# A table of places for tile 0's work and the warm-up products after the scan

## The chip, the cores and the metric

The kernel runs on the eight cores of one Trainium2 chip. Four batches are spread over them, two cores to a batch; no core talks to another. The metric is the device time of the slowest core, in microseconds, and the time of a kernel is the median of its runs.

## What is computed

Four layers follow each other on x (4 batches, 512 tokens, 128 features), with a context of 154 tokens. The reference, cut to its order:

```python
x = L0(x, ctx, ...)   # cross attention, 8 heads, then a recurrence over the 512 tokens:
                      #   s = silu(s @ A.T) + u_t ; x = x + states @ Cmat + mod
x = L1(x, ctx)        # cross attention, 16 heads of 8, residual, LayerNorm
x = L2(x, ctx)        # causal self attention (L2S), cross attention (L2X), gelu MLP, each with LayerNorm and residual
x = L3(x, ctx)        # causal cross attention, 16 heads of 64, residual
```

## The kernel before

Each core keeps all 512 tokens of its batch as four blocks of 128 up to L2S's keys. From L2S's queries on it works on its own 256 tokens only, in two tiles of 128: tile 0 (its tokens of the first 256) and tile 1 (of the last 256).

The recurrence ("the scan") is 511 dependent steps of one TensorE product and one Silu on ScalarE. While it runs, the other work of L0's last blocks, of L1 for three blocks and of L2S and L2X for tile 0 is put between its steps. When the last state is there, what is left is called the tail here: for the fourth block L1, and for tile 1 L2S, L2X, the MLP and L3; for tile 0 the MLP and L3. The change is in the tail alone.

`make_plan` (L152) writes one list of steps. Every engine then runs through that list in order and issues its own instructions of each step, so the list is the order of each engine's queue. Engines meet at semaphores alone. A step's names:

- `turn` transposes normalised rows; `project` makes queries or keys; `parts` and `stack` (24 products with a matrix of places) cut the queries in three bf16 parts and lay them out; `max` is one bank of raw scores, which VectorE reduces to a row maximum (L1461); `negmax` and `negmaxT` negate, cut and transpose the maxima (copied at L1199 by ScalarE and L1416 by VectorE); `score` is one bank of scores with its Exp (L1231); `attend` multiplies by the values; `attended_out`, `weigh`, `attendedT` and `back` divide by the sums and project back to the residual, which VectorE adds (L1527).
- `ln` and `norm` are a LayerNorm: three VectorE instructions, one on GpSimd (L851) and the last on VectorE (L1334). `affine` is L1's gain and bias.
- `mlp1`, `mlp2` are the MLP with four Gelu (L1257) between; `project3` makes L3's queries (L1517), `turn3` and `out3` are L3's output. `table` makes ScalarE load a function table ahead of its use (L1244).
- `warm` is a 128x512 bf16 product of constants whose result nobody reads. It keeps TensorE busy.

The banks G0 and G1 carry most small products of both tiles. A step that wants G0 waits until VectorE or ScalarE has copied out whatever the list put into G0 before it. Raw scores alternate between two banks, and so do the scores.

The tail's order before: `main` is tile 1's list, in which `None` marks a pause, a place where the next step waits for another engine. `mixed` (L399) puts one item of `beside` (tile 0's MLP and L3) and one `warm` at each pause, and two `warm` where no item is left. The first 22 items go beside the steps up to L2X's end, the others beside tile 1's MLP and L3:

```python
    beside, now = [item for item in mlp(0) + wide(0) if item], 22
    emit(mixed(main, beside[:now]))
    emit(mixed(mlp(1)[:before_gelu] + [table("Gelu")] + mlp(1)[before_gelu:] + wide(1), beside[now:]))
```

Of the kernel before, what the change touches and what calls it, by code (L numbers as in the profile page):

```python
# [142 lines left out]
class Step:  # L143


    def __init__(self, kind, args, n):
        self.kind, self.args = kind, args
        self.g0, self.g1, self.mx, self.ba, self.nm, self.u, self.f = (n[k] for k in EVENTS[:7])
        self.l, self.a, self.o, self.sp, self.xp, self.ln, self.nz, self.xd = (n[k] for k in EVENTS[7:])


def make_plan():  # L152
# [245 lines left out]
    def mixed(main, rest=()):  # L398

        out, rest = [], list(rest)  # L400
        for item in main:
            if item:
                out.append(item)
            else:
                out += rest[:1] + [warm] * (1 if rest else 2)
                rest = rest[1:]
        return out + rest

    def emit(items):
        for item in items:  # L410
            if item:
                item()
# [67 lines left out]
    main, after_burst = [], False  # L480
# [43 lines left out]
    def mlp(i):  # L524
        return norm("o", i, 1) + [None, turn("mlp", "o", i, 1), later("prebias", "bfc2", "o", i, 1, xd=1), None,
                                  lambda: add("mlp1", i, needs["turned", "mlp", i], g1=1), table("Exp"), None, None,
                                  later("mlp2", i, g0=1), None] + \
            norm("o", i, 1) + [None, turn(L3, "o", i, 1), None, later("prebias", "L3bo", "o", i, 1, xd=1),
                               lambda: project3(i, 0), None, lambda: project3(i, 1), None]

    def wide(i):
        out = run([(L3, i)])
        for half in range(2):
            out += [None, lambda half=half: add("turn3", i, half, count["o"], g0=1), None]
        return out + [later("out3", i, g0=1)]

    def halves(layer, b):
# [18 lines left out]
    main = second(last, "stack") + PAUSE + run([(L1, last)]) + [back(L1, last, 1), None] + \  # L556
        into_self(last, "stack") + PAUSE + halves(L2S, 1) + [back(L2S, 1, 1), None] + front(L2X, 1, 1, "stack") + \
        [later("prebias", "L2Xbo", "o", 1, 1, xd=1)] + [None] + run([(L2X, 1)]) + [back(L2X, 1, 1), None]
    beside, now = [item for item in mlp(0) + wide(0) if item], 22
    emit(mixed(main, beside[:now]))  # L560

    before_gelu = 6
    emit(mixed(mlp(1)[:before_gelu] + [table("Gelu")] + mlp(1)[before_gelu:] + wide(1), beside[now:]))
    return plan, dict(count)


# [1115 lines left out]
```

## Time and profile before

| | us |
|---|---|
| median of 3 runs (lowest, highest) | 516.28 (515.74, 516.73) |
| the profiled execution's own time | 515.12 |
| its span, slowest core (core 6) | 513.0 |
| spans of the eight cores | 510.2 to 513.0 |
| start of the last Silu of the scan on core 6 | 361.9 |
| from there to the end of core 6's span | 151.1 |
| TensorE busy over the span (page) | 458.1 (89%) |
| VectorE, ScalarE, GpSimd busy | 192.1, 158.9, 28.2 |

The profile is one execution on core 6. Times in the rows below count from the start of its span. TensorE's share of busy time has the warm-up products in it, so it does not say how much of the time is needed: that is read stage by stage, from what each stage waits for last. A timeline row that ends in x8 holds eight instructions of one form in a row. PE is TensorE's products, PEld its weight loads, DVE is VectorE, ACT ScalarE, POOL GpSimd.

### The profile page before, as it was taken

The numbers are of one execution on the slowest core, as the hardware profiler recorded it, in microseconds if no ns is written. First come the engines' busy times: TensorE is split into PE (matmuls) and PEld (weight loads), VectorE is DVE, ScalarE is ACT, GpSimd is POOL, SyncE is SP. The second block draws the span as 40 slices with busy tenths as digits, with TensorE's granted clock in tenths as the row PEclk, the third lists the DMA queues.
The fourth block names the chain that finished last, engine by engine and source line by source line (L and its number), as shares of the span: only waits on it lengthen the run. The fifth ranks groups of instructions, "written<-read, shape, count | busy, mean of one in ns | idle before, by whom it ended". The sixth has DMA issues, their size and how long they took to land.

```text
span 513.0 us, 9544 instructions; the slowest of 8 cores (510.2 to 513.0 us)
## 1 busy us (share of the span) xinstructions
PE 458.1 (89%) x3767; PEld 256.2 (50%) x3767; DVE 192.1 (37%) x575; ACT 158.9 (31%) x631; POOL 28.2 (6%) x60
## 2 busy tenths in 40 slices
PE   1388999999999999999999899999777888689987
PEld 0143455554445544445555444565445534348775
DVE  2544155332232521233332245215345772532612
ACT  1012325322343233352225433633240024037020
POOL 2108200000000000000000000000000000000000
PEclk9998999999999999999999999999887998989999
DMA  4493100300100200000200020000100100000000
GB/s 113 94 270 133 48 1 6 73 3 1 31 1 1 64 15 11 22 1 1 51 13 1 3 62 1 1 2 1 32 0 2 31 1 1 1 2 1 0 7 6
DMA packets 24388, 14.23 MB, mean 28 GB/s; under 512 B 20786, under 2 KB 23346, under 8 KB 24082
## 3 DMA queue, kind: packets, MB, share of 16 engines
q1 hardware_dynamic: 24056, 12.89, 9.6%
q10 hardware_dynamic: 288, 0.73, 0.5%
q8 instruction: 31, 0.51, 0.4%
q14 instruction: 13, 0.11, 0.1%
HBM read 10.19 MB, written 3.42 MB: 27 GB/s over the span
## 4 chain that ended last, share of the span: by engine, by line
PE 80%; DVE 10%; ACT 4%; issue 3%; DMA 2%; POOL 1%; DVEq 0%; SPq 0%; POOLq 0%; ACTq 0%
PE bank L867 78%; DVE negmax L1461 2%; DMA residual<-in_x 2%; ACT probs L1231 1%; ACT L1252 1%; PE bank L1102 1%; PE bank L899 1%; POOL rstd L851 1%; PE bank L1117 1%; DVE normed L1334 1%; DVE stats L1320 0%; DVE attended L1477 0%; ACT L1231 0%; DVE parts L1280 0%; DVE L_attendedT L1545 0%
## 5 line engine op out<-in xcount | busy, mean ns | idle before, releaser
L867 PE MATMUL bank<-warm_columns,warm_weights 128*128 128x128 bf16 (+2 forms) x999 | 244.7, 311 | 4.5 <-ACT probs L1231 2.2
L867 PEld LDWEIGHTS bank<-states_and_inputs,params 128*65 128x65 f32 x1022 | 100.5, 135 | 127.0 <-ACT states_and_inputs L1252 117.2
L1252 ACT ACTIVATE states_and_inputs<-bank 64x1 f32<-64x1 f32 x511 | 83.9, 164 | 198.8 <-PE bank L867 198.7
L867 PE MATMUL bank<-states_and_inputs,params 128*65 128x1 f32 x1022 | 140.6, 207 | 0.9 <-ACT states_and_inputs L1252 0.6
L867 PEld LDWEIGHTS bank<-warm_columns,warm_weights 128*128 128x128 bf16 x999 | 89.5, 113 | 15.8 <-issue 8.6
L1461 DVE TENSOR_REDUCE negmax<-bank 128x2 f32<-128x320 f32 (+4 forms) x100 | 53.5, 548 | 70.3 <-PE bank L867 70.1
L1231 ACT ACTIVATE probs<-bank 128x512 f32<-128x512 f32 x64 | 37.0, 596 | 28.2 <-PE bank L867 27.7
L851 POOL TENSOR_TENSOR rstd<-rstd 128x1 f32<-128x1 f32 (+2 forms) x19 | 11.3, 592 | 424.0 <-DVE rstd L1325 424.0
L867 PE MATMUL bank<-L_queries,L_keys 102*128 102x128 bf16 (+4 forms) x224 | 24.2, 253 | 2.5 <-DVE L_queries L1416 1.9
L867 PE MATMUL bank<-L_keys,L_queries 96*128 96x160 bf16 (+2 forms) x96 | 24.8, 332 | 1.8 <-DVE negmax L1461 1.0
L867 PEld LDWEIGHTS bank<-L_queries,L_keys 102*128 102x128 bf16 (+4 forms) x224 | 18.0, 128 | 10.3 <-issue 3.0
L1477 DVE COPY attended<-bank 128x512 f32<-128x512 f32 (+1 forms) x10 | 5.8, 585 | 44.1 <-PE bank L867 44.1
L867 PE MATMUL bank<-consts 128*128 128x512 bf16 (+3 forms) x56 | 18.5, 330 | 0.0
L1416 DVE CAST L_queries<-bank 3x512 bf16<-3x512 f32 (+1 forms) x14 | 9.8, 697 | 15.3 <-PE bank L867 15.2
L867 PEld LDWEIGHTS bank<-L_keys,L_queries 96*128 96x128 bf16 (+1 forms) x96 | 11.2, 134 | 7.6 <-DVE negmax L1461 4.9
L1494 DVE RECIPROCAL reciprocals<-bank 128x16 f32<-128x16 f32 (+2 forms) x20 | 4.3, 217 | 26.8 <-PE bank L867 15.1
L1527 DVE TENSOR_TENSOR residual<-bank,residual 128x128 f32<-128x128 f32 (+1 forms) x10 | 3.2, 318 | 29.1 <-PE bank L867 29.1
L867 PE MATMUL bank<-L2S_queries,L2S_keys 102*128 102x128 bf16 x96 | 9.7, 228 | 2.2 <-DVE L2S_queries L1416 1.6
L1477 DVE COPY L_attended<-bank 128x512 f32<-128x512 f32 x2 | 1.4, 692 | 27.1 <-PE bank L867 27.1
L867 PE MATMUL bank<-normedT_own,params 128*128 128x128 f32 x56 | 9.9, 323 | 1.0 <-DVE residual L1527 0.5
L867 PE MATMUL bank<-consts,negmax_parts 128*6 128x128 bf16 (+2 forms) x98 | 10.0, 232 | 0.8 <-issue 0.4
L867 PE MATMUL bank<-probs,L_values 128*16 128x128 f32 (+1 forms) x192 | 10.5, 309 | 0.0
(170 smaller groups left out, 419.6 us busy)
## 6 DMA issues: line engine op xcount, KB each, us to landing
params<-in_params SPq DMA_DIRECT2D x1, 2125.0 KB, 16.7
parts_dram<-parts SPq DMA_DIRECT2D x10, 192.0 KB, 2.2
params<-in_params SPq DMA_DIRECT2D x1, 1670.0 KB, 11.0
L2S_keys<-parts_dram SPq DMA_DIRECT2D x8, 96.0 KB
parts_dram<-parts SPq DMA_DIRECT2D x3, 240.0 KB, 2.7
consts<-in_consts SPq DMA_DIRECT2D x1, 672.0 KB, 17.5
parts_dram<-parts SPq DMA_DIRECT2D x1, 576.0 KB, 3.2
L_queries<-parts_dram SPq DMA_DIRECT2D x1, 576.0 KB
```

The source lines that it names most:

```text
L851: nc.gpsimd.tensor_tensor(RS[0:p, 1, at:at + n], RS[0:p, 0, at:at + n], RS[0:p, 2, at:at + n], ALU.pow).then_inc(rstd_ready, 1)
L867: return nc.tensor.matmul(out, lhsT, rhs, start=start, stop=stop, skip_group_check=True)
L899: ins = nc.tensor.transpose(G0[:, b * C:(b + 1) * C], rows, ident())
L1102: ins = nc.tensor.transpose(G0[:, p * 128:(p + 1) * 128], OS[side][:, p * C:(p + 1) * C], ident())
L1117: nc.tensor.transpose(G1[:, 0:C], CTK[:, side, :], ident()).then_inc(g1_full, 1)
L1231: nc.scalar.activation(out, SBK[st.u % 2][:, 0:w], ACT.Exp).then_inc(p_ready, 1)
L1252: nc.scalar.activation(ZU[0:S, t:t + 1], SCAN[0:S, t:t + 1], ACT.Silu).then_inc(silu_ready, 1)
L1334: ins = nc.vector.tensor_scalar(out[0:p, first + b, :], src[0:p, first + b, :], MV[0:p, at + b, 0:1], RS[0:p, 1, at + b:at + b + 1], ALU.s ...
L1416: nc.vector.tensor_copy(*negmax_rows(st)).then_inc(g0_free if st.args[-1] else g1_free, 1)
L1461: nc.vector.tensor_reduce(NMX[:, slot, h0:h0 + n_h], MB[i][:, 0:n_h * n].rearrange("p (h n) -> p h n", h=n_h), AXX, ALU.max, negate=True). ...
L1477: nc.vector.tensor_copy(OS[side][:, 0:n], OB[i][:, 0:n]).then_inc(o_free, 1)
L1494: link(nc.vector.reciprocal(REC[:, 0:n], w[:, :, layer.hd]))
```

## The change

A table `TAIL` names, for positions in tile 1's list, how many items of tile 0's list and how many warm-up products follow the item that stands there. Tile 1's list is now one piece, from L1 to L3's output; pauses in it do nothing but count. Tile 0's items keep their own order, as do tile 1's. In the tail 79 warm-up products become 92; every other instruction stays, and none changes its shape. New line numbers are 15 higher below the table.

```diff
--- before.py
+++ after.py
@@ -147,6 +147,18 @@
         self.kind, self.args = kind, args
         self.g0, self.g1, self.mx, self.ba, self.nm, self.u, self.f = (n[k] for k in EVENTS[:7])
         self.l, self.a, self.o, self.sp, self.xp, self.ln, self.nz, self.xd = (n[k] for k in EVENTS[7:])
+
+
+TAIL = {
+    4: (0, 3), 5: (0, 2), 6: (1, 0), 8: (1, 0), 12: (0, 1), 14: (0, 1), 15: (2, 1), 17: (1, 0), 19: (1, 0),
+    23: (1, 1), 25: (0, 1), 27: (0, 1), 28: (1, 0), 33: (2, 0), 34: (1, 1), 36: (0, 1), 39: (0, 2), 40: (0, 2),
+    46: (0, 2), 47: (0, 1), 51: (1, 0), 52: (0, 1), 53: (1, 0), 54: (0, 3), 56: (0, 2), 57: (0, 1), 59: (0, 2),
+    60: (1, 3), 62: (0, 4), 63: (0, 1), 64: (2, 0), 67: (1, 0), 75: (0, 1), 80: (1, 0), 82: (1, 0), 83: (2, 0),
+    91: (0, 1), 92: (0, 1), 95: (0, 1), 108: (0, 3), 109: (0, 1), 110: (0, 3), 122: (0, 1), 125: (0, 2), 126: (0, 3),
+    127: (0, 3), 129: (1, 2), 132: (1, 1), 135: (0, 1), 136: (0, 5), 137: (0, 2), 138: (0, 1), 141: (0, 1),
+    143: (0, 1), 145: (0, 2), 146: (0, 1), 153: (0, 1), 154: (0, 1), 155: (0, 2), 156: (0, 2), 171: (1, 0),
+    173: (0, 4), 176: (1, 0), 180: (1, 1), 182: (1, 0), 185: (1, 0), 190: (1, 0), 194: (1, 2), 198: (1, 0),
+    202: (0, 1), 205: (1, 0), 207: (1, 0), 209: (1, 0), 214: (1, 0), 227: (0, 1), 230: (0, 3)}
 
 
 def make_plan():
@@ -556,11 +568,14 @@
     main = second(last, "stack") + PAUSE + run([(L1, last)]) + [back(L1, last, 1), None] + \
         into_self(last, "stack") + PAUSE + halves(L2S, 1) + [back(L2S, 1, 1), None] + front(L2X, 1, 1, "stack") + \
         [later("prebias", "L2Xbo", "o", 1, 1, xd=1)] + [None] + run([(L2X, 1)]) + [back(L2X, 1, 1), None]
-    beside, now = [item for item in mlp(0) + wide(0) if item], 22
-    emit(mixed(main, beside[:now]))
-
     before_gelu = 6
-    emit(mixed(mlp(1)[:before_gelu] + [table("Gelu")] + mlp(1)[before_gelu:] + wide(1), beside[now:]))
+    main += mlp(1)[:before_gelu] + [table("Gelu")] + mlp(1)[before_gelu:] + wide(1)
+    beside = [item for item in mlp(0) + wide(0) if item]
+    for k, item in enumerate(main):
+        n_beside, n_warm = TAIL.get(k, (0, 0))
+        emit([item] + beside[:n_beside] + [warm] * n_warm)
+        beside = beside[n_beside:]
+    assert not beside
     return plan, dict(count)
```

**VectorE, from L1's residual add in the tail to the second LayerNorm behind it.** L1527 is the add, L1517 writes L3 queries of tile 0, L1320 to L1334 are a LayerNorm of tile 1, L1531 and L1532 L1's gain and bias. Before:

```order
L1527 TENSOR_TENSOR residual<-bank,residual 128x128
L1517 SCALAR_TENSOR_TENSOR L_queries<-bank,scaled_bias 128x4x128
L1320 BN_STATS stats<-residual 128x6
L1323 BN_AGGR mean_var<-stats 128x2
L1325 TENSOR_SCALAR rstd<-mean_var 128x1
L1517 SCALAR_TENSOR_TENSOR L_queries<-bank,scaled_bias 128x4x128
L1334 TENSOR_SCALAR normed<-residual,mean_var,rstd 128x128
L1531 TENSOR_TENSOR residual<-normed,params 128x128
L1532 TENSOR_TENSOR residual<-residual,params 128x128
L1320 BN_STATS stats<-residual 128x6
L1323 BN_AGGR mean_var<-stats 128x2
L1325 TENSOR_SCALAR rstd<-mean_var 128x1
```

and now (each line number is 15 higher):

```order
L1542 TENSOR_TENSOR residual<-bank,residual 128x128
L1335 BN_STATS stats<-residual 128x6
L1338 BN_AGGR mean_var<-stats 128x2
L1340 TENSOR_SCALAR rstd<-mean_var 128x1
L1349 TENSOR_SCALAR normed<-residual,mean_var,rstd 128x128
L1546 TENSOR_TENSOR residual<-normed,params 128x128
L1547 TENSOR_TENSOR residual<-residual,params 128x128
L1335 BN_STATS stats<-residual 128x6
L1338 BN_AGGR mean_var<-stats 128x2
L1340 TENSOR_SCALAR rstd<-mean_var 128x1
L1532 SCALAR_TENSOR_TENSOR L_queries<-bank,scaled_bias 128x4x128
L1349 TENSOR_SCALAR normed<-residual,mean_var,rstd 128x128
```

The first L1517 of tile 0 stood ahead of tile 1's statistics and the second ahead of its first L1334. Now the first stands behind the statistics of the second LayerNorm, and the second behind its L1349, which is the last row shown.

**TensorE, from the end of L2X's products of tile 1 to the transpose for its MLP.** The probs product is L2X's last `attend`, L1102 the `weigh` (L1117 now), L1117 the `attendedT` (L1132 now), `bank<-negmaxT,consts` opens a score of L3 of tile 0. Before:

```order
L867 MATMUL bank<-probs,L2X_values 16x128 x12
L867 MATMUL bank<-warm_columns,warm_weights 128x512 x2
L1102 MATMUL bank<-params,attended 128x128 x4
L867 MATMUL bank<-warm_columns,warm_weights 128x512 x2
L1117 MATMUL bank<-params,attended_tok 128x128
L867 MATMUL bank<-warm_columns,warm_weights 128x512 x2
L867 MATMUL bank<-params,attendedT 128x128
L867 MATMUL bank<-warm_columns,warm_weights 128x512 x2
L867 MATMUL bank<-consts,negmax_parts 128x128
L867 MATMUL bank<-warm_columns,warm_weights 128x512
L867 MATMUL bank<-negmaxT,consts 128x128
L867 MATMUL bank<-consts 128x128
```

and now, up to that `attendedT` and the first product behind it:

```order
L882 MATMUL bank<-probs,L2X_values 16x128 x12
L882 MATMUL bank<-negmaxT,consts 128x128
L882 MATMUL bank<-consts 128x128
L882 MATMUL bank<-L_queries,L_keys_left 64x128 x2
L882 MATMUL bank<-negmaxT,consts 128x128
...
L882 MATMUL bank<-L_queries,L_keys_left 64x128 x2
L1117 MATMUL bank<-params,attended 128x128 x4
L882 MATMUL bank<-warm_columns,warm_weights 128x512 x4
L1132 MATMUL bank<-params,attended_tok 128x128
L882 MATMUL bank<-L_queries,L_keys 128x128
```

L3's scores of tile 0 began behind `back` (params,attendedT); their left part now stands ahead of the `weigh`, and the first full one right behind the `attendedT`. The second and the third follow behind `back`, ahead of the MLP's transpose.

**ScalarE, from L2X's attendedT to the last Exp of tile 0.** L1257 is the Gelu, L1231 the Exp, L1244 a table step. Before:

```order
L1199 ACTIVATE attendedT<-bank 128x128
L1199 ACTIVATE negmaxT<-bank 128x128
L1231 ACTIVATE probs_left<-bank 128x512
L1244 ACT_TABLE_LOAD
L1244 ACTIVATE scaled_bias<-rstd 128x1
L1231 ACT_TABLE_LOAD
L1231 ACTIVATE probs<-bank 128x512
L1257 ACT_TABLE_LOAD
L1257 ACTIVATE mlp_hidden<-bank,params 128x128 x4
L1244 ACT_TABLE_LOAD
L1244 ACTIVATE scaled_bias<-rstd 128x1
L1231 ACTIVATE probs<-bank 128x512 x3
```

and now:

```order
L1246 ACTIVATE probs<-bank 128x512 x4
L1246 ACTIVATE probs_left<-bank 128x512
L1214 ACTIVATE attendedT<-bank 128x128
L1246 ACTIVATE probs<-bank 128x512 x3
L1259 ACT_TABLE_LOAD
L1259 ACTIVATE scaled_bias<-rstd 128x1
L1272 ACTIVATE mlp_hidden<-bank,params 128x128 x4
L1259 ACT_TABLE_LOAD
L1259 ACTIVATE scaled_bias<-rstd 128x1
L1246 ACTIVATE probs<-bank 128x512
L1214 ACTIVATE negmaxT<-bank 128x128
```

The three full Exp stand ahead of the Gelu's table, so four table loads have become two.

## Rows read from the trace of the kernel before

**Rows 1.** The page's chain of work that ended last, shares by engine.
```profile
PE 80%; DVE 10%; ACT 4%; issue 3%; DMA 2%; POOL 1%; DVEq 0%; SPq 0%; POOLq 0%; ACTq 0%
```

**Rows 2.** Windows of core 6: busy PE, PEld, DVE, ACT, POOL; then granted clock, DMA.
```profile
368.00:369.00 1.00, 1.00 (x12) 1.00 (x11) 0.00 (x0) 0.48 (x1) 0.00 (x0) 0.50 0.06 16
362.00:511.00 149.00, 124.24 (x981) 81.57 (x979) 67.53 (x189) 35.76 (x63) 3.85 (x7) 0.93 0.02 6
```

**Rows 3.** Timeline (start us, duration us, engine, line, operation): L1's front.
```profile
366.44 0.40 DVE L1372 TENSOR_SCALAR normedT_own<-bank,params 128x128 f32<-128x128 f32 x1
...
367.00 2.76 PE L867 MATMUL bank<-parts,L_queries 128*96 128x128 bf16 x24 [1.31 <-DVE normedT_own L1372]
...
369.80 0.69 DVE L1389 CAST L_queries<-bank 96x512 bf16<-96x512 f32 x1 [2.95 <-PE bank L867]
...
370.63 1.13 PE L867 MATMUL bank<-normedT_own,params 128*128 128x128 f32 x8 [0.44 <-DVE L_queries L1389]
...
372.36 3.60 DVE L1461 TENSOR_REDUCE negmax<-bank 128x2 f32<-128x320 f32 x8 [1.16 <-PE bank L867]
```

**Rows 4.** Timeline: L1's scores and output, then the way to L2S.
```profile
378.63 0.74 PE L867 MATMUL bank<-L_queries,L_keys 102*64 102x128 bf16 x12 [1.08 <-DVE L_queries L1416]
...
384.32 0.69 DVE L1477 COPY attended<-bank 128x512 f32<-128x512 f32 x1 [5.75 <-PE bank L867]
...
389.17 0.29 DVE L1527 TENSOR_TENSOR residual<-bank,residual 128x128 f32<-128x128 f32 x1 [1.50 <-PE bank L867]
...
392.54 0.29 DVE L1320 BATCH_NORM_STATS2 stats<-residual 128x6 f32<-128x128 f32 x1
...
397.29 0.33 PE L899 MATMUL bank<-params,normed 128*128 128x128 f32 x1 [0.20 <-DVE normed L1334]
```

**Rows 5.** Timeline: L2S's stacking, maxima, first score; L3 maxima of tile 1.
```profile
404.66 1.51 PE L867 MATMUL bank<-parts,L_queries 128*96 128x128 bf16 x24 [0.74 <-issue]
...
408.89 5.14 DVE L1461 TENSOR_REDUCE negmax<-bank 128x1 f32<-128x512 f32 x8
...
416.14 0.40 PE L867 MATMUL bank<-L2S_queries,L2S_keys 102*128 102x128 bf16 x4 [0.79 <-DVE L2S_queries L1416]
...
481.82 5.38 PE L867 MATMUL bank<-L_keys,L_queries 128*128 128x308 f32 x16
```

**Rows 6.** Timeline: L2X's stacking, scores and output.
```profile
443.43 1.51 PE L867 MATMUL bank<-parts,L_queries 128*96 128x128 bf16 x24 [1.17 <-issue]
...
452.68 0.74 PE L867 MATMUL bank<-L2X_queries,L2X_keys 102*64 102x128 bf16 x12 [0.79 <-DVE L2X_queries L1416]
...
457.20 0.69 DVE L1477 COPY attended<-bank 128x512 f32<-128x512 f32 x1 [4.57 <-PE bank L867]
...
460.60 0.29 DVE L1527 TENSOR_TENSOR residual_own<-bank,residual_own 128x128 f32<-128x128 f32 x1 [1.38 <-PE bank L867]
```

**Rows 7.** Timeline: from L2X's end to tile 1's last scores.
```profile
461.32 0.23 PE L867 MATMUL bank<-negmaxT,consts 128*128 128x128 bf16 x1 [0.15 <-ACT negmaxT L1199]
...
463.66 0.39 PE L867 MATMUL bank<-warm_columns,warm_weights 128*128 128x512 bf16 x1
...
463.89 0.27 PE L899 MATMUL bank<-params,normed_own 128*128 128x128 f32 x1
...
464.39 1.28 ACT L1244 ACT_TABLE_LOAD   x1
...
465.69 0.20 ACT L1244 ACTIVATE scaled_bias<-rstd 128x1 f32<-128x1 f32 x1
...
468.31 0.38 PE L867 MATMUL bank<-L_queries,L_keys 128*128 128x128 f32 x2
...
469.80 0.38 PE L867 MATMUL bank<-warm_columns,warm_weights 128*128 128x512 bf16 x1
...
489.23 2.05 PE L867 MATMUL bank<-params,L_attendedT 128*128 128x128 f32 x16 [1.37 <-DVE L_attendedT L1545]
...
491.33 0.22 PE L867 MATMUL bank<-consts,negmax_parts 128*128 128x128 bf16 x1
```

## The prediction

> **What bounds the kernel now.** I read the page's chain first, then the granted clock of the tail, then the tail's timeline stage by stage. The chain [rows 1] is TensorE for 80% and VectorE for 10%: no transfer and no other engine sets the end, so the tail's 151 us are to be read as TensorE's and VectorE's queues. TensorE's 124.24 busy of 149 us [rows 2] would leave 25 us, but its warm-up products and its pipelining are in that number, so I don't use it as a bound. In its place I ask at each stage what tile 1's next step waited for. The reader is to see three things. Twice TensorE or VectorE served a tile 0 item while tile 1's input lay ready [rows 3, 4]. From L2X's end to L3's last scores TensorE is nearly always issuing, so there only less work or better filled waits earlier can help [rows 7]. And the granted clock is 0.93 over the tail: it stands at one of two levels, 2.4 GHz and 1.2 GHz (0.50 in a window of [rows 2]), so the low level held for about 2 x 0.07 x 149 = 21 us.
>
> The scan, which ends at 361.9 us, is not touched; everything before it I cost at nothing. Both kernels issue the same useful instructions in the tail, so every term is one of order or of clock.
>
> **1. L1's front.** TensorE's stacking starts at 367.00, right behind the VectorE copy of tile 0's transpose, which ends at 366.84 and frees G0; tile 1's own parts were ready about 0.4 earlier. That transpose now stands behind. Another 0.3 is three small VectorE instructions of tile 0's LayerNorm ahead of L1's copy, each 0.29 or less by their like in L1 [rows 4]. After the last copy of the queries (369.80 + 0.69 = 370.49) the maxima start only at 372.36: 1.87 later, with `mlp1` of tile 0 (1.13) between [rows 3]. Now `mlp1` stands behind the fourth maximum and only one bias add precedes: 0.45, so 1.4 saved. Together **-2.1**. In exchange a copy and an add of tile 0 (0.4 and 0.3) and the wait behind them go between the maxima, whose eight take 3.60: **+0.8**.
>
> **2. L1's scores and output.** Scores to the copy of the result: 384.32 - 378.63 = 5.69; the same steps in L2X take 457.20 - 452.68 = 4.52 at the high level [rows 4, 6]. The difference of 1.17 is clock and is counted in 8. New between them: three warm-up products at 0.23 (463.66 to 463.89 [rows 7]) and a transpose, partly in waits: **+0.5**. From that copy to the residual add L1 takes 4.85 and L2X 3.40 [rows 4, 6]; L1's had tile 0's second transpose and its copy ahead of its own `attendedT`, which now stand among the scores, and part of the 1.45 is clock: **-1.2**.
>
> **3. From L1's residual to L2S's transpose: the largest stall.** The add ends at 389.46, but tile 1's statistics start at 392.54: VectorE's queue had L3 queries of tile 0 (L1517) ahead, and these waited for `project3`. From the statistics to the transpose it is 4.75 more, 0.5 of it because the second L1517 is ahead of the normalisation [rows 4]. In the new order both stand behind the first LayerNorm, the first in the wait for GpSimd. So 7.83 becomes 0.1 + 4.25 + 0.05 = 4.4: **-3.4**. The second L1517 now stands ahead of L2S's copy; this is 0.35, and is paid out of the next term.
>
> **4. L2S's front.** Six of L3's eight maxima of tile 0 used to share the queues from here on, and a warm-up product waited for one of their banks; now three stand ahead of the stacking, and only one ahead of the parts it waits for. Transpose to stacking was 7.37 [rows 4, 5] and comes to 7.0: -0.4. Stacking to the first of L2S's maxima was 408.89 - 404.66 = 4.23, with the negation of L3's maxima, an L3 bank and four warm-up products in it [rows 5]; now one L3 bank (5.38 / 8 = 0.67) and the own rows: 3.2, so -1.05. **-1.45**.
>
> **5. L2S's scores.** From the last of the eight maxima (408.89 + 5.14 = 414.03) to the first score took 2.1 [rows 5]. Four L3 banks now stand in there: two reductions ahead of the copy of the negated maxima, and two products of 0.67, each waiting for a reduction, ahead of the score. That is +0.9. Three warm-up products stand in a stretch in which TensorE issues without a gap (+0.65), seven around the second half's negation and its first score (+0.6). **+2.1**.
>
> **6. L2S's output and L2X's front.** Warm-up products outlast their waits by one here and there, and the negation of L3's maxima precedes the residual add on VectorE: +0.4 and +0.25. **+0.65**.
>
> **7. From L2X's end.** Before, from the transpose for tile 1's MLP (463.89) to the negated maxima of L3 (491.33) 27.4 us pass [rows 7]. Three full scores of tile 0 (469.80 - 468.31 = 1.49 each, 4.5) have moved ahead of that transpose, eight of eleven warm-up products are gone (1.8), and the wait of 1.37 ahead of `out3` goes, since both halves' transposes now stand among the maxima. TensorE kept busy gives 27.4 - 7.7 = 19.7; I take 19.9. What moved ahead is not free: the left scores (461.32 to 463.66 = 2.34) and one full score outlast the waits for VectorE that they fill, and the second and third fill the LayerNorm's wait and 0.7 more; the transpose comes 2.0 later. 27.4 - 19.9 - 2.0 = **-5.5**. Two of four table loads of ScalarE also go. On the path they show as the Gelu's late start, but TensorE had other work then, so they are inside the 5.5 and worth nothing alone.
>
> A rule against the reading of that: a load takes 1.28 and the next activation starts at 465.69, 0.02 behind its end [rows 7]. The Trainium skill ("ScalarE: Activation LUTs", What ACT_TABLE_LOAD costs) puts 1.38 us of drain on each switch besides; two switches fewer would by that page be 5.3 us of ScalarE time and not 2.6. The row shows no drain, and the sum has none.
>
> **8. The clock.** The 24 stacking products take 2.76 at the low level and 1.51 at the high one [rows 3, 6]; L1's scores lost 1.17. So a low stretch costs about 1.2. Four such stretches lie on the path outside terms 2 and 3 (stacking and scores of L1, L2S's second half, L2X's negation): 4.8 if all went. They follow stretches in which TensorE had little to issue, and 13 more warm-up products (92 for 79) stand largely there. But L2X's maxima still leave TensorE waiting for VectorE, and a warm-up product in a low stretch costs double. I take half: **-2.4**, the bounds being +1.5 and -4.8.
>
> **Sum.** Order: -2.1 + 0.8 + 0.5 - 1.2 - 3.4 - 1.45 + 2.1 + 0.65 - 5.5 = -9.6; with the clock -12.0. The new profiled span should be near 501.0 and its own time 503.1; the profiled execution of before (515.12) lies 1.16 under the median of 516.28, to which I apply the same difference: **504.3 us**. L3's last stage (scores to the end, 491.3 to 513.0) has the same order and stays. Bounds of the unknown: term 7 between -2.0 (only the stalls go, the moved scores pay for themselves) and -7.0; term 5 between 0 and +3; term 3 between -2.5 and -3.8.
>
> **Rivals.**
> (a) The clock does not recover: as many low stretches as now, elsewhere. For it speaks that the gaps behind each chain of small steps stay, against it that warm-up products now fill them to the length of the wait. Term 8 is 0: 506.7 us.
> (b) The moved L3 scores don't fit: tile 1's chain through the MLP is longer than TensorE's work beside it, and term 7 is -2.0. Rows 7 speak against it (TensorE issues without a pause from 461.32 to 469.80); for it, that the Gelu's wait is no longer filled by scores. 507.8 us, with a full clock loss 510.2.
> (c) All low stretches go: 501.9 us.
> (d) Slower: the clock falls in the last 50 us, which TensorE alone bounds. There each microsecond at the low level costs half of one. To eat 12.0 + 1.0 it needs 26 us more at the low level than I expect, a granted clock of the tail below 0.87 instead of 0.93. It would give 517.4 or more. The rows show the fall only behind sparse stretches, and this stage becomes denser, so it is unlikely.
> (e) The table's positions don't meet the steps they are meant for, and items of tile 0 come late. The printed order speaks against this: the counts of warm-up products match the waits. Then of the terms only the front's -2.1 is left: 514.2 us.
>
> **How the numbers follow.** Forecast (clock half recovered, within 1.5 of 504.3) 0.5; (a) 0.17; (b) 0.12; (c) 0.13; (d) 0.03; (e) 0.05. The range goes from (c) to between both ends of (b): 501.6 to 508.8, and leaves (d), (e) and the far end of (b) out. A measurement here can tell about 0.2%, 1.0 us, from no change. Faster by more: 0.95; the same 0.02; slower 0.03.
>
> **What would show it.** Right: L1's maxima within 0.6 of the last copy of its queries; statistics of L1's LayerNorm 0.1 behind the residual add; two table loads of ScalarE fewer in the last 60 us; MLP transpose to L3's negated maxima near 20 us; granted clock of the tail 0.95 or more. Wrong: the transpose for tile 1's MLP more than 3 us later against L2X's last product; waits of TensorE for VectorE among L2S's scores over 3 us; a clock below 0.93.

## The result and the profile after

| | us |
|---|---|
| before, median of 4 runs beside the change (lowest, highest) | 516.46 (515.74, 516.73) |
| changed, median of 4 runs (lowest, highest) | 501.62 (499.56, 502.05) |
| ratio of the runs, 95% interval | 0.9707 (0.9678 to 0.9736) |
| the profiled execution's own time, its span on the slowest core (core 4) | 502.05, 499.9 |
| spans of the eight cores | 496.6 to 499.9 |

The change makes the kernel 2.9% faster, 2.7 us below the forecast of 504.3. The ratio applied to the 516.28 of the table ahead of the prediction gives 501.15, 0.45 below the lower end of the range.

The page's chain of the changed kernel answers to [rows 1]:

```profile
PE 81%; DVE 8%; issue 5%; ACT 4%; DMA 1%; POOL 1%; DVEq 0%; POOLq 0%; ACTq 0%
```

Its shares are those of before: TensorE still sets the end. The gain has to be read stage by stage. The timeline of core 4, in the columns of [rows 3] to [rows 7]; the line numbers are 15 higher, and in the experiments higher again by the lines that an edit adds:

```profile
363.92 0.29 DVE L1542 TENSOR_TENSOR residual<-bank,residual 128x128 f32<-128x128 f32 x1 [4.11 <-PE bank L882]
...
367.20 1.51 PE L882 MATMUL bank<-parts,L_queries 128*96 128x128 bf16 x24 [1.24 <-issue]
...
369.56 0.88 DVE L1476 TENSOR_REDUCE negmax<-bank 128x2 f32<-128x320 f32 x2
...
376.70 0.41 PE L882 MATMUL bank<-L_queries,L_keys 102*64 102x128 bf16 x8 [0.79 <-DVE L_queries L1431]
...
381.55 0.69 DVE L1492 COPY attended<-bank 128x512 f32<-128x512 f32 x1 [1.41 <-PE bank L882]
...
385.04 0.29 DVE L1542 TENSOR_TENSOR residual<-bank,residual 128x128 f32<-128x128 f32 x1 [1.47 <-PE bank L882]
385.46 0.29 DVE L1335 BATCH_NORM_STATS2 stats<-residual 128x6 f32<-128x128 f32 x1
...
389.68 0.33 PE L914 MATMUL bank<-params,normed 128*128 128x128 f32 x1 [1.37 <-DVE normed L1349]
...
400.06 2.58 DVE L1476 TENSOR_REDUCE negmax<-bank 128x1 f32<-128x512 f32 x4 [0.52 <-PE bank L882]
...
408.14 0.39 PE L882 MATMUL bank<-L2S_queries,L2S_keys 102*128 102x128 bf16 x4
...
430.33 0.29 DVE L1542 TENSOR_TENSOR residual_own<-bank,residual_own 128x128 f32<-128x128 f32 x1
...
437.80 2.30 DVE L1476 TENSOR_REDUCE negmax<-bank 128x2 f32<-128x320 f32 x5
...
456.48 0.29 DVE L1542 TENSOR_TENSOR residual_own<-bank,residual_own 128x128 f32<-128x128 f32 x1 [2.23 <-PE bank L882]
...
459.38 0.27 PE L914 MATMUL bank<-params,normed_own 128*128 128x128 f32 x1
...
461.91 1.14 ACT L1272 ACTIVATE mlp_hidden<-bank,params 128x128 f32<-128x128 f32 x4 [0.22 <-PE bank L882]
...
478.25 0.22 PE L882 MATMUL bank<-consts,negmax_parts 128*128 128x128 bf16 x1
```

The reader is to see four things. The 24 stacking products of L1 take 1.51 us and not 2.76 as in [rows 3]: TensorE ran at the high level there. The statistics (385.46) start 0.42 behind the start of the residual add (385.04), where [rows 4] has 392.54 - 389.17 = 3.37. L2S's first score comes 8.08 behind its first maximum; in [rows 5] it is 7.25. From the MLP's transpose to the negated maxima of L3 it is 478.25 - 459.38 = 18.87, where [rows 7] has 27.44.

**A table of stages.** In the trace of every run the same rows of VectorE mark the stages: the residual add behind the scan, the first maximum of L1, of L2S, of L2X and of L3 for tile 1, and the residual adds of L2S, L2X and of the end. The table gives the us between them, as the mean over the eight cores, and the low-clock time: twice the sum of (1 - granted clock) over windows of 1 us from 362 to 496 us, again the mean of eight cores. The two rows in bold are the kernels of the prediction; the others are the experiments below.

| kernel | to L1 max | to L2S max | to L2S add | to L2X max | to L2X add | to L3 max | to end | sum | low us |
|---|---|---|---|---|---|---|---|---|---|
| **before** | 9.22 | 35.38 | 29.61 | 7.47 | 14.86 | 22.05 | 28.09 | 146.7 | 16.6 |
| **changed** | 5.64 | 30.47 | 30.28 | 7.47 | 17.16 | 14.31 | 26.86 | 132.2 | 2.1 |
| e1_old_places | 7.94 | 36.44 | 31.86 | 9.03 | 15.23 | 21.59 | 27.88 | 150.0 | 15.4 |
| e2_old_warm | 6.40 | 31.06 | 29.86 | 7.47 | 18.65 | 16.10 | 27.62 | 137.2 | 9.8 |
| e3_no_warm | 6.79 | 33.12 | 28.67 | 9.18 | 18.65 | 14.09 | 26.87 | 137.4 | 41.4 |
| e4_scores_back | 5.63 | 30.53 | 30.28 | 7.47 | 14.68 | 18.44 | 27.33 | 134.4 | 2.8 |
| e5_two_more_loads | 5.63 | 30.44 | 30.28 | 7.47 | 17.68 | 16.71 | 27.02 | 135.2 | 4.8 |
| e6_project_ahead | 5.64 | 33.23 | 30.56 | 7.47 | 16.84 | 14.31 | 26.87 | 134.9 | 5.1 |
| e7_warm_in_maxima | 5.64 | 30.56 | 30.28 | 7.47 | 17.04 | 14.31 | 27.34 | 132.6 | 1.3 |
| e8_less_warm_in_L2S | 5.64 | 30.65 | 29.19 | 7.67 | 16.67 | 14.31 | 26.87 | 131.0 | 2.2 |
| e9_L3_maxima_later | 5.64 | 30.64 | 30.50 | 7.47 | 16.38 | 14.31 | 26.87 | 131.8 | 5.6 |
| e10_warm_in_waits | 5.63 | 30.63 | 29.19 | 7.67 | 17.59 | 14.31 | 26.87 | 131.9 | 1.7 |
| e11_front_filled | 5.63 | 30.76 | 28.69 | 7.47 | 16.67 | 14.31 | 26.87 | 130.4 | 1.4 |
| e12_changed_again | 5.63 | 30.64 | 30.28 | 7.67 | 17.68 | 14.31 | 26.87 | 133.1 | 3.8 |

Of the changed kernel the stage to L3's maximum is 14.31 or 14.32 on all eight cores, and so are most stages to 0.02 us on cores without a low stretch; the second varies by 0.4. So a larger spread between cores is the clock, and a stage's smallest value is its order. Between the two kernels the sum falls by 14.5. The smallest values of the stages of before (8.15, 34.63, 28.05, 7.46, 13.87, 22.04, 28.08) sum to 142.3, those of the changed kernel (5.63, 30.30, 30.27, 7.47, 16.31, 14.31, 26.86) to 131.2, which is 11.1 less. Not all of that is order, since every core of before had a low stretch somewhere in the second stage, so that even its smallest value, 34.63, holds some. But each part of the stage was passed at the high level by some core: 15.18 from L1's first maximum to its residual add (core 3), 6.67 from there to L2S's transpose (cores 0, 1, 2 and 7) and 11.61 on to L2S's first maximum (all cores), together 33.46. That is 1.2 below 34.63. So some 9.9 of the 14.5 are order and 4.6 are clock.

The table starts at the residual add behind the scan. Where that add stands in a profile differs from run to run: at 363.1 us in the mean over the cores in the changed kernel, at 362.1 in e4, at 364.7 in e6 and at 364.4 in e12. A difference between two medians holds some of this too.

### The profile page after: what moved, and what is told of

Same layout as the page of the kernel before. It is cut to its first block, busy times and chain, and to the rows that moved or that the text cites. A ratio compares the mean times of both kernels' runs of the same rounds, so it can differ in the third digit from the quotient of the medians.

```text
span 499.9 us, 9581 instructions; the slowest of 8 cores (496.6 to 499.9 us)
## 1 busy us (share of the span) xinstructions
PE 452.6 (91%) x3780; PEld 253.3 (51%) x3780; DVE 193.1 (39%) x575; ACT 156.5 (31%) x629; POOL 28.2 (6%) x60
## 4 chain that ended last, share of the span: by engine, by line
PE 81%; DVE 8%; issue 5%; ACT 4%; DMA 1%; POOL 1%; DVEq 0%; POOLq 0%; ACTq 0%
PE bank L882 78%; DVE negmax L1476 2%; ACT L1267 1%; DMA context<-in_context 1%; ACT probs L1246 1%; POOL rstd L866 1%; PE bank L1117 1%; PE bank L914 1%; DVE stats L1335 1%; PE bank L1132 1%; DVE normed L1349 0%; PE bank L1201 0%; ACT L1246 0%; DVE parts L1295 0%; DVE normedT L1387 0%
## 5 line engine op out<-in xcount | busy, mean ns | idle before, releaser
L1246 ACT ACTIVATE probs<-bank 128x512 f32<-128x512 f32 x64 | 37.1, 596 | 30.5 <-PE bank L882 29.8
L882 PE MATMUL bank<-L2S_keys,L2S_queries 96*128 96x512 bf16 x24 | 9.1, 384 | 2.3 <-issue 1.2
L914 PE MATMUL bank<-params,normed 128*128 128x128 f32 x12 | 3.3, 340 | 8.2 <-DVE normed L1349 8.2
L1307 DVE TENSOR_SCALAR L_keys<-bank,params 64x160 f32<-64x160 f32 x16 | 6.1, 383 | 10.3 <-PE bank L882 10.2
```

The costliest lines, as they stand in the source:

```text
L882: return nc.tensor.matmul(out, lhsT, rhs, start=start, stop=stop, skip_group_check=True)
L914: ins = nc.tensor.transpose(G0[:, b * C:(b + 1) * C], rows, ident())
L1246: nc.scalar.activation(out, SBK[st.u % 2][:, 0:w], ACT.Exp).then_inc(p_ready, 1)
L1307: return nc.vector.tensor_scalar(out, in_, scale, bias, ALU.mult, ALU.add)
```

## Experiments

Times are medians beside runs of the kernel before on the same chip; the chips differ by up to 1.5 us, so I compare by the ratio. The changed kernel has 0.9707, and 0.9734 when it was run again (e12). A difference of 0.3%, 1.4 us, between two ratios of different rounds therefore says little, and the stages decide.

**1. Which part of the change holds the clock?** e1_old_places keeps the items of tile 0 where they were, one per pause, and takes only the warm-up products from the table; e2_old_warm does the reverse. `old` holds the places by the rule of `mixed`; the lines that fill it are left out here. e3_no_warm leaves out every warm-up product of the tail.

```diff
-        n_beside, n_warm = TAIL.get(k, (0, 0))
+        n_beside, n_warm = old.get(k, (0, 0))[0], TAIL.get(k, (0, 0))[1]   # e1
+        n_beside, n_warm = TAIL.get(k, (0, 0))[0], old.get(k, (0, 0))[1]   # e2
+        n_beside, n_warm = TAIL.get(k, (0, 0))[0], 0                       # e3
```

> Tile 0's items stand where they stood before (one per pause), only the 92 warm-up products stand as in the changed kernel. Theory A (order and clock add up: the order alone is worth some 10 us, the clock and with it the warm-up products some 4.6): the clock's part comes back alone, about 512 us, low-clock time of the tail from 17 to under 8 us per core; the stalls of the order stay (statistics of L1's LayerNorm 3 us behind the residual add). Theory B (the clock recovers because the order closes the gaps, the warm-up products are worth nothing): 516 to 517 us, low-clock time as before, 14 to 20 us.

Measured 519.34 us, ratio 1.006 (1.0036 to 1.0084); 15.4 us at the low level per core.

> Tile 0's items stand as in the changed kernel, the warm-up products by the old rule (one per pause while an item was left, else two; 79). Theory A: 505 to 506.5 us, the low stretches of the kernel before are largely there (10 us or more per core). Theory B: within 1 us of the changed kernel, 501 to 502.5, low-clock time under 6 us.

Measured 505.40 us, ratio 0.9801 (0.9764 to 0.9838); 9.8 us at the low level.

> Tile 0's items stand as in the changed kernel, all warm-up products of the tail are left out (they compute nothing that is used). Theory A: the clock falls behind every chain of small steps, 30 us or more of the tail at the low level; with the 92 products' own time given back where they outlast a wait (some 3 us) and the low level costing half of what lies on TensorE, 506 to 512 us. Theory B: 499 to 502 us, the clock as in the changed kernel.

Measured 506.89 us, ratio 0.9826 (0.9795 to 0.9858); 41.4 us at the low level.

Theory A has e2 and e3 right and misses e1 by 7 us: the clock's part does not come back alone. Theory B misses all three. Of the 14.5 us of low level that the change removes, the order alone removes 6.8 (16.6 to 9.8, e2), the products at their new places alone 1.2 (e1), both together all 14.5. The products fit the waits of the new order and not those of the old one: there the stages are 3.3 us longer in sum than with the 79 of the old rule, with 1.1, 2.3 and 1.6 us more in the second to the fourth. e2 shows a second thing that is no clock at all. In it, as in the kernel before, 21 warm-up products stand behind L2X's residual add; in the changed kernel 8. The two last stages are 1.79 and 0.76 longer in e2, and equally so on all eight cores. A warm-up product in a row of them takes 0.22 of TensorE's time (five take 1.28 in the timeline under 7), so 13 of them are 2.9 us, and 2.55 show: there TensorE has its own work, and most of their time is paid for. e3 has 39 us more at the low level than the changed kernel, and its stages are only 5.2 us longer in sum: four of them grow by 7.0, and two that keep the high level shrink by 1.8, since no products stand in them. The windows of its core 5, columns as in [rows 2]:

```profile
390.00:399.00 9.00, 5.75 (x29) 4.69 (x30) 6.55 (x23) 0.00 (x0) 1.10 (x2) 0.86 0.09 22
399.00:432.00 33.00, 28.89 (x295) 15.60 (x294) 19.62 (x42) 10.05 (x17) 0.00 (x0) 0.95 0.03 7
433.00:454.00 21.00, 12.97 (x78) 8.61 (x82) 9.44 (x31) 3.26 (x7) 0.55 (x1) 0.51 0.00 1
```

From 433 to 454 the clock is low throughout, but TensorE is busy for 13 of 21 us even so: a low microsecond there costs a fraction, since the small steps wait for VectorE and GpSimd. So all the warm-up products of the tail together are worth 1.2% (0.9826 to 0.9707; 0.9% against e12's 0.9734), and placed by the old rule they are worth nothing in the new order (stages of 137.2 in e2 and 137.4 in e3). The new order without any of them is 1.7% faster than the kernel before with its 79 (e3).

**2. Term 7.** e4_scores_back puts the left and the first three full L3 scores of tile 0 back behind tile 1's last LayerNorm and around its MLP.

```diff
+TAIL.update({171: (0, 0), 176: (0, 0), 180: (1, 1), 182: (0, 0), 184: (1, 0), 185: (0, 0), 188: (1, 0), 189: (2, 0)})
```

> Undoes the move of L3's scores of tile 0 alone: the left ones and one full one stand behind tile 1's last LayerNorm statistics and the MLP transpose, two full ones behind the first MLP products, as before; with the warm-up products around them as in the changed kernel. My term 7 (the moved scores fill waits of VectorE, net 5.5 forecast, 6.6 measured with eight warm-up products fewer and two table loads fewer): 3 to 5 us slower than the changed kernel, 504.5 to 506.5. Rival (the gain of that stretch comes from the fewer warm-up products, and from both halves' transposes standing among the maxima): within 1.5 us of it, 501 to 503. The transpose for tile 1's MLP comes 1.5 to 2 us earlier in either case, and the residual add too.

Measured 503.70 us, ratio 0.9772 (0.9730 to 0.9815). L2X's stage is 14.0 without a low stretch, where the changed kernel has 16.3; the next is 18.44 and not 14.31. So the moved scores bring 4.13 and cost 2.31, net 1.8. By the ratio e4 is 0.65% or 3.3 us above the changed kernel, which is within the 3 to 5 expected, but only 0.4% or 2.0 us above the same kernel in e12. Low stretches near 492 on three cores, at 1.25 each, are a part of the 3.3; how the rest of it comes about is not shown. The gain of the move itself is 1.8.

e5_two_more_loads puts two more table switches ahead of the Gelu's.

```diff
+    more, gelu = [table("Gelu"), table("Exp")], table("Gelu")
+    main[185] = lambda: emit(more + [gelu])
```

> Changed kernel with two more table switches of ScalarE (Gelu, Exp) ahead of its switch to Gelu for tile 1's MLP; each is one load and one activation of 128x1. Reading of the row (a load costs its 1.28 us and nothing besides): the first Gelu starts 2 x (1.28 + 0.2 + 0.02) = 3.0 us later against the MLP transpose, and the program is 1.5 to 3.0 us slower than the changed kernel (503 to 504.7), since TensorE's scores of tile 0 beside it cover 1.5 us at most. Rival, the drain of 1.38 us on each switch that the Trainium skill states ("ScalarE: Activation LUTs", What ACT_TABLE_LOAD costs): 5.8 us later, the program 4.3 to 5.8 slower (506 to 507.5). If the two loads saved by the change were inside other work, as I took them to be, the same 3.0 us can't hide here, where the scores have moved ahead.

Measured 505.56 us, ratio 0.9789 (0.9769 to 0.9808). The timeline of its core 2:

```profile
460.20 1.28 ACT L1261 ACT_TABLE_LOAD   x1
...
461.49 0.20 ACT L1261 ACTIVATE scaled_bias<-rstd 128x1 f32<-128x1 f32 x1
461.70 1.28 ACT L1261 ACT_TABLE_LOAD   x1
462.99 0.20 ACT L1261 ACTIVATE scaled_bias<-rstd 128x1 f32<-128x1 f32 x1
463.20 1.28 ACT L1261 ACT_TABLE_LOAD   x1
464.50 0.20 ACT L1261 ACTIVATE scaled_bias<-rstd 128x1 f32<-128x1 f32 x1
464.60 1.12 ACT L1274 ACTIVATE mlp_hidden<-bank,params 128x128 f32<-128x128 f32 x4
465.10 1.17 PE L884 MATMUL bank<-params,mlp_hidden 128*128 128x128 f32 x8 [1.73 <-ACT mlp_hidden L1274]
```

Three loads, each starting 0.01 us behind what precedes, and each activation 0.01 to 0.02 behind its load: a switch costs its 1.28 and its 0.20 and nothing besides. The transpose for tile 1's MLP starts at 459.38 here as on core 4 of the changed kernel, and the Gelu at 464.60, 2.69 later than at 461.91; TensorE waits 1.73 for it. The stage is 16.32 on cores without a low stretch, 2.0 longer; the ratio is 4.2 us above that of the changed kernel (2.8 above e12), more than the 1.5 to 3.0 expected. In the profile low stretches come on top of the 2.0 (two cores in this stage, four in L2X's, one at the end), but the stages are only 3.0 longer in the mean, so a part of the 4.2 is not explained. The drain of 1.38 us on each switch of the Trainium skill ("ScalarE: Activation LUTs", What ACT_TABLE_LOAD costs) is not in this trace: as an estimate from that figure the Gelu would start 2.69 + 2 x 1.38 = 5.45 later. The table loads that the change saves are therefore not inside other work in the new order: there two of them are worth 2.0 us.

**3. Term 3.** e6_project_ahead puts L3's projections of tile 0 ahead of tile 1's first LayerNorm again.

```diff
+TAIL.update({45: (1, 0), 47: (1, 1), 51: (0, 0), 53: (0, 0)})
```

> Undoes my term 3 alone: L3's two projections of tile 0 stand ahead of tile 1's first LayerNorm again. If the LayerNorm's statistics wait behind the bias adds of these projections in VectorE's queue, the way from L1's maxima to L2S's maxima grows from 30.5 us to 32.5 to 33.9 and the program by 2.0 to 3.4, 503.6 to 505.0. Rival (the gain there came from the clock and from L1's scores): under 0.7 us, 502.3 or less.

Measured 506.81 us, ratio 0.9802 (0.9766 to 0.9837). The stage is 32.33 to 32.81 on the cores without a low stretch there (two of them at 32.33 and 32.46 were at the high level throughout the tail) and 33.1 to 34.3 on the others: 1.9 for the order, up to 1.9 more for the clock, which falls behind the new stall (388 to 398 us). On two cores a wait of 1.9 so cost 3.8. The time lies above the 503.6 to 505.0 expected; the stages are 2.7 longer in the mean, and the tail started 1.6 later in this profile than in that of the changed kernel.

**4. Can the rest of the low stretches go?** In the changed kernel they lie in L2X's maxima. Windows of its core 4:

```profile
436.00:438.00 2.00, 2.00 (x24) 1.28 (x21) 1.01 (x3) 0.59 (x1) 0.00 (x0) 1.00 0.00 0
438.00:441.00 3.00, 1.94 (x7) 0.57 (x6) 2.96 (x8) 0.00 (x0) 0.00 (x0) 1.00 0.00 0
441.00:448.00 7.00, 5.96 (x36) 3.84 (x37) 1.81 (x6) 2.32 (x4) 0.00 (x0) 0.55 0.01 4
```

```diff
+TAIL.update({147: (0, 1), 148: (0, 1), 149: (0, 1), 150: (0, 1), 151: (0, 1), 152: (0, 1)})   # e7
```

> Changed kernel with six more warm-up products, one behind each of L2X's maxima but the first and the last, where the only low stretches are left in it (439 to 448 us). In these the way from L2X's first maximum to its residual add is 16.3 us on cores without a low stretch and 17.8 to 18.7 on those with one. If the products fill the waits for VectorE and hold the clock: 16.3 to 16.6 on all cores, the slowest core 1.4 to 2.4 us faster, 499.5 to 500.5. Rival (the products come late for a bank or outlast the waits): 16.9 or more on all cores, 501.5 to 503.

Measured 500.91 us, ratio 0.9696 (0.9678 to 0.9713). L2X's stage is 17.03 to 17.05 on all cores: the clock holds, and the products cost 0.72. Against the mean of 17.16 that is nothing, against the slowest core's 18.68 it is 1.6; the interval overlaps that of the changed kernel, so no gain is shown for the whole.

**5. Term 5, the warm-up products.**

```diff
+TAIL.update({91: (0, 0), 92: (0, 0), 95: (0, 0), 108: (0, 1), 110: (0, 0), 109: (0, 1)})   # e8
```

> Changed kernel with eight warm-up products fewer among L2S's scores (three where TensorE issues without a gap, five of seven around the second half's negation). From L2S's first maximum to its residual add the changed kernel takes 30.3 us on every core, the kernel before 28.05 on cores without a low stretch there. If these products outlast their waits as my term 5 had it (0.65 + 0.6): 29.0 to 29.5, the program 0.8 to 1.3 faster, 500.3 to 501. Rival (the clock falls in the second half instead): 30.5 or more on some cores, a low stretch of 3.4 us or more at 415 to 430, 501.5 to 503.

Measured 500.43 us, ratio 0.9683 (0.9657 to 0.9709). L2S's stage is 29.18 to 29.25 on all cores, 1.09 shorter, and no low stretch comes in its place there. At 0.22 each the eight products are 1.8 us; 1.1 of that had been paid for.

**6. Useful work in place of warm-up products.** e9 takes L3's last four maxima of tile 0 out of L2S's front too and puts them in waits of L2S's output and L2X's front (with six warm-up products fewer there, not four as I had expected).

```diff
 # e8, and
+TAIL.update({80: (0, 0), 82: (0, 0), 83: (0, 0), 125: (1, 0), 126: (0, 2), 129: (0, 2), 132: (0, 1), 134: (1, 0),
+             136: (0, 3), 140: (2, 0), 141: (0, 0), 160: (1, 0), 166: (1, 0)})
```

> The kernel of the run before with fewer warm-up products in L2S (29.2 us from L2S's first maximum to its residual add), and besides the last four of L3's eight maxima of tile 0 taken out of L2S's front and put where both engines wait: one behind L2S's attended product, one behind the LayerNorm's statistics, two behind the parts ahead of L2X's stacking (four warm-up products fewer there); the negation of L3's maxima goes into L2X's scores. If four banks in L2S's front are what my term 5 charged (0.9) and the new places are covered by waits: L2S's stretch 28.1 to 28.5, the 7.47 from its residual add to L2X's first maximum unchanged, the program 0.5 to 1.1 faster than that kernel, 499.3 to 500. Rival (nothing is free: VectorE's reductions end up ahead of tile 1's steps at the new places): the 7.47 grows by what L2S's stretch loses, 500.0 to 501.5.

Measured 500.41 us, ratio 0.9681 (0.9661 to 0.9701): as fast as e8 and no faster. The new places are free: 7.47 from L2S's residual to L2X's first maximum as before, and L2X's stage 16.37 to 16.39 on all eight cores with no low stretch, though not one warm-up product more stands in it. But L2S's stage is 29.8 to 31.2, for the clock now falls there on all cores. Windows of its core 4:

```profile
404.00:407.00 3.00, 1.24 (x8) 0.42 (x8) 2.50 (x7) 0.00 (x0) 0.00 (x0) 1.00 0.00 0
407.00:413.00 6.00, 5.21 (x34) 2.81 (x32) 2.72 (x4) 1.79 (x3) 0.00 (x0) 0.54 0.01 3
```

So the banks that I had called a burden seem to have held the clock as well; e11 below bears this out. Its timeline shows the two waits they left, 1.67 and 0.79:

```profile
406.74 0.38 PE L885 MATMUL bank<-consts,negmax_parts 128*6 128x128 bf16 x4 [1.67 <-issue]
407.16 0.70 DVE L1434 CAST L2S_queries<-bank 6x512 bf16<-6x512 f32 x1 [0.52 <-PE bank L885]
407.92 0.61 PE L885 MATMUL bank<-L2S_queries,L2S_keys 102*128 102x128 bf16 x4 [0.79 <-DVE L2S_queries L1434]
```

e10_warm_in_waits asks instead whether three products are enough among L2X's maxima, with three more at the end.

```diff
 # e8, and
+TAIL.update({147: (0, 1), 149: (0, 1), 151: (0, 1), 226: (0, 1), 227: (0, 2)})
```

> The same kernel with fewer warm-up products in L2S, and six products more: three among L2X's maxima (six of them held the clock on all cores but cost 0.72 us), three around the last two transposes of the output, where a low stretch of 3.4 us was left on three cores of the last run (28.1 instead of 26.86 us from L3's first maximum of tile 1 to the end). If three hold the clock and lie in waits: L2X's stretch 16.3 to 16.7 on all cores, the end 26.9 on all, the program 0.7 to 1.6 faster, 498.8 to 499.8. Rival (it only moves the low stretches, or costs what it saves): 500 to 501.

Measured 501.22 us, ratio 0.9700 (0.9679 to 0.9721). A miss: L2X's stage is 17.04 on the cores without a low stretch and 18.5 on three others. Three products cost what six do (0.72), and the clock falls on three of eight cores, no better than without any (two to seven of eight in the changed kernel, e4, e5, e6, e8 and e12).

**7. The waits filled.** e11 is e9 with five and three products in the two waits; e12 is the changed kernel, unedited, in the same rounds.

```diff
 # e9, and
+TAIL.update({80: (0, 5), 83: (0, 3)})
```

> The kernel with L3's maxima of tile 0 later, and eight warm-up products in the two waits that they left in L2S's front (1.67 us of TensorE ahead of the transposes of the negated maxima, 0.79 behind them): five and three. If the clock fell there in that kernel (406 to 413 us on all cores, 29.8 to 31.2 us from L2S's first maximum to its residual add) only because these waits stood empty, L2S's stretch comes to 28.1 to 28.5 on all cores, the 16.4 from L2X's first maximum to its residual add stays, no core has a low stretch between 362 and 495, and the program is 1.5 to 2.5 us faster than that kernel: 498.0 to 499.2. Rival (it falls elsewhere, or the products outlast the waits): 499.8 to 501.

> The changed kernel itself, unedited, on the same chip and in the same rounds, for a direct comparison: 501.0 to 502.2 us, a low stretch at 439 to 448 us on three to five cores, 30.3 us from L2S's first maximum to its residual add on all of them.

Measured 499.77 us for e11, ratio 0.9677 (0.9650 to 0.9703), and 502.67 for the changed kernel, 0.9734 (0.9713 to 0.9756): 2.9 us or 0.6% between the medians, and the intervals don't meet. The time is 0.6 above the range that I had expected and at the edge of the rival's; L2S's stage is 28.69 on all eight cores, 0.2 above its range. The timeline of its core 4 at the same place:

```profile
404.81 1.28 PE L885 MATMUL bank<-warm_columns,warm_weights 128*128 128x512 bf16 x5 [0.23 <-issue]
...
406.25 0.38 PE L885 MATMUL bank<-consts,negmax_parts 128*6 128x128 bf16 x4 [0.15 <-issue]
406.56 0.82 PE L885 MATMUL bank<-warm_columns,warm_weights 128*128 128x512 bf16 x3
406.67 0.70 DVE L1434 CAST L2S_queries<-bank 6x512 bf16<-6x512 f32 x1 [0.52 <-PE bank L885]
407.42 0.40 PE L885 MATMUL bank<-L2S_queries,L2S_keys 102*128 102x128 bf16 x4
```

The score starts 0.75 behind the start of VectorE's copy, as it did without the products in between (407.92 - 407.16 = 0.76), and its four products take 0.40 and not 0.61. e11 is the fastest version that was run beside the changed kernel. Against e8 and e9 (0.9683 and 0.9681) its ratio shows no gain; its stages are the shortest in sum, 130.4 for 131.0 and 131.8. What stays in it is the start of the tail itself, which differs by up to 2 us between cores, and a low stretch on two cores.

## Why the prediction was right and where it was wrong

Core 6 of before against core 4 of the changed kernel, from the rows named there:

| term | forecast | measured |
|---|---|---|
| 1, front | -2.1 + 0.8 | -3.76 with clock, +0.87 |
| 2, L1's scores and output | +0.5 - 1.2 | -0.84 with clock, -1.36 |
| 3, to L2S's transpose | -3.4 | -3.48, of which 2.0 order |
| 4, L2S's front | -1.45 | -0.51 - 0.71 = -1.22 |
| 5, L2S's scores | +2.1 | stage without low stretches 28.05 to 30.28: +2.2, 0.15 of it term 6's |
| 6 | +0.65 | +0.15 + 0.00 |
| 7, from L2X's end | -5.5 | -8.57 + 1.93 = -6.6 |
| 8, clock | -2.4 (bound -4.8) | -4.6 by the stages; low-clock time per core 16.6 to 2.1 us |

**The step that failed is the choice in term 8.** I took half of the low stretches to go and put -2.4 for them. Seven eighths of their time went, and they gave back 4.6 us; rival (c), all of them gone, 501.9, with a chance of 0.13, is nearly what happened. The order came to -9.9 where I had -9.6, so by the stages the clock is nearly all of what was missing. That the order's sum fits is in part luck: terms 3 and 7 were off by more than that, in opposite ways, as the next paragraphs show. Two arguments misled me in term 8. That L2X's maxima leave TensorE waiting is true, and the low stretches that are left in the profile lie exactly there, but no others do. That "as many low stretches elsewhere" might come rests on the chains of small steps staying: e2 shows that filling their waits with tile 0's items at the right places already takes 6.8 us of low level away without any new product.

**Term 7 was short by 1.1.** What I counted in it is there: the three scores (4.5), eight of eleven warm-up products (1.8) and the wait of 1.37. What I left out is L3's sixteen raw score products of tile 1. Before, they stand in a row and take 5.2 us (481.82 in [rows 5] to 487.04), since the groups of four wait for VectorE's reductions to free a bank (the trace names L1461 ahead of the fifth product). In the new order tile 0's products and transposes stand between the groups, and the four groups take 1.05, 1.10, 1.04 and 1.03, together 4.2. Core 6 of before, then core 4 of the changed kernel:

```profile
487.04 0.60 PE L1186 MATMUL bank<-params,L_attended 128*128 128x128 f32 x4
```

```profile
470.06 1.21 PE L882 MATMUL bank<-L_keys,L_queries 128*128 128x308 f32 x4
471.11 0.60 PE L882 MATMUL bank<-L_values_left,probs_left 128*128 128x260 f32 x2
...
472.38 1.25 PE L882 MATMUL bank<-L_keys,L_queries 128*128 128x308 f32 x4
473.48 0.60 PE L1201 MATMUL bank<-params,L_attended 128*128 128x128 f32 x4
```

The two table loads are no part of the 1.1, but e5 shows a weakness in how I costed them. I took them to be inside TensorE's work and worth nothing alone; in the old order, where TensorE had scores of tile 0 to fill the Gelu's wait with, that wasn't tested. The same change that removes the loads moves these scores ahead, and the cover is gone: two loads cost 2.0 there. e4 gives the scores' own part, 1.8 net, and e2 the fewer warm-up products, 2.55 in the two last stages for 13 products, where I had counted 1.8 for the eight up to L3's negated maxima.

**Term 3's size was right for a wrong reason.** -3.4 and -3.48 agree, but [rows 4] lie on a core with a low stretch from 387 to 394 us. Core 0 of before passed there at the high level:

```profile
388.51 0.29 DVE L1527 TENSOR_TENSOR residual<-bank,residual 128x128 f32<-128x128 f32 x1 [1.04 <-PE bank L867]
...
390.98 0.29 DVE L1320 BATCH_NORM_STATS2 stats<-residual 128x6 f32<-128x128 f32 x1
...
395.18 0.33 PE L899 MATMUL bank<-params,normed 128*128 128x128 f32 x1 [0.20 <-DVE normed L1334]
```

The statistics start 2.46 behind the start of the add there and not 3.37, and the transpose 6.67 behind it and not 8.12; the changed kernel has 4.64. So the order is worth 2.0, less than the 2.5 at the small end of my bounds, and e6, which puts the stall back, has the same 6.67. The other 1.4 is clock, which I had booked as order.

Term 5 holds in size: e8 shows 1.09 for eight warm-up products (1.25 forecast for ten). The rest, some 1.0, I had put to the four L3 banks (0.9); e11, without the banks but with eight products in the waits that they left, is 0.5 shorter than e8, so their own share is not separated. Terms 4 and 6 are within 0.5. Rival (b) fell: the moved scores do fit. Rival (d), a fall of the clock in the last 50 us, didn't come in the profiled run, but e4, e5 and e7 show it on one to three cores between 491 and 499 us, at 1.25 us each; what sets it off stays open.

## What to carry to other kernels

Read the same stage on every core: the shortest shows the order, the spread shows the clock, and a difference read off one core mixes both. Where no core passes a stage at the high level, split it: some core may pass each part so. Fill waits of TensorE with another tile's work first and with warm-up products only where a wait is left, counted to its length; in a stage that TensorE bounds most of a product's time is paid for (2.55 of 2.9 us for 13), and products placed for the old order were worth nothing in the new one. Where an edit is costed at nothing because something covers it, look whether another edit of the same change moves the cover.

## What I had not expected of the hardware

The low level of the clock is cheap where the chain is made of small dependent steps: 39 us more of it in e3 lengthened the stages by 5.2 us in sum, in which the time that 92 products no longer take is included; the four stages that grew did so by 7.0. And what holds it need not stand where it falls: e9, with L3's maxima in place of warm-up products and idle time at 427 to 437 us, has no low stretch at 439 to 448 on any core, where the changed kernel and e12 have one on four and seven of eight. In e11, which has the same work there, one of eight cores has one, so it is made rarer and not impossible. Each of these is one profiled execution, and e4, e5 and e8, whose order from 427 to 448 us is that of the changed kernel, have it on three, four and two of eight. The windows of the maxima themselves look alike (TensorE busy for 2.07 of 3 us from 439 on in e9's core 4, against 1.94 from 438 on in that of the changed kernel, where the clock fell); why the one holds and the other falls stays open.
